# Lengths and variances by token, first loads in order of need, and new instruction orders in a two-stack transformer kernel

## The chip, the cores and the metric

One Trainium2 chip, all 8 of its cores. Each core runs the same program on its own data and exchanges nothing with the others. The time is device microseconds (us) of the slowest core, from the program's first instruction to its last, as the median of several runs. The profile is of one execution and shows the slowest core of it (core 3 here).

## The reference

Input `x` is 4 sequences of 512 tokens with 128 features. Three stages follow one another:

```python
x = x + 0.5 * ffn(layernorm(x))      # "stack" 1: six layers
x = x + attn(layernorm(x))           # one full softmax attention, 128 features wide
x = x + 0.5 * ffn(layernorm(x))      # stack 2, same weights as stack 1
```

`ffn` is itself a transformer. Each of its six layers does

```python
q, k, v = split(shift_tokens(x) @ Wqkv)            # 16 heads of 64
q = l2norm(q) * q_scale;  k = l2norm(k) * k_scale  # l2norm: t / max(|t|, 1e-12)
q, k = rotary(q), rotary(k)                        # with a position-dependent scale
sim = 8 * q @ k.T   # windows of 32 tokens, each sees itself and the window before
x = softmax(masked sim) @ v @ Wo + x
xn = layernorm(shift_tokens(x)) * g + b
x = (a * gelu(gate)) @ W2 + b2 + x                 # a, gate = split(xn @ W1 + b1)
```

`shift_tokens` takes the upper half of the features from the token before. Everything is float32; only the projections to q, k and v run in a faster float32 form, with weights and inputs split into a high and a low part (three products for one).

## The kernel before, in words

**Layout.** Features lie on the 128 partitions, tokens along the free dimension. X is the state, Z the working state of a stack. A core holds a whole sequence (512 tokens) in stack 1 and in the attention. In stack 2 it computes fewer and fewer tokens, since two cores share a sequence.

**Steps and units.** A stack is 12 *steps*: six layers times two chunks of tokens. In stack 1 each step has 256 tokens (2 *tiles* of 128). In stack 2 the steps with an even number have 256 (the first) or 224 tokens, also 2 tiles, and the others have 128, 1 tile. So 18 steps have 2 tiles and 6 have 1. Each step has 4 *units* of 4 heads, which makes 96 units: 72 of 2 tiles and 24 of 1.

**One unit** runs through all engines:

- TensorE (PE) projects keys and queries (`project`, L499 to L502) and, between them, values (`some_values`, L533 to L535).
- ScalarE (ACT) squares both (`square`, L856); VectorE (DVE) multiplies them with the rotary tables (L1115); GpSimd (POOL) adds the terms (L1344, L1351).
- `lengths` (PE, through `sum_to_rows`, L449) sums the squares of a head. The stationary operand is the constant `head_sel` (128x32), the squares stream past it. The sums come out as *rows*: each strip of 32 PSUM partitions holds one window of 32 tokens, and each head is repeated 8 times.
- `clamp_lengths` (DVE, L1160), `guess_lengths` (ACT: L880 logarithm, L883 exponential) and `root_lengths` (DVE: L1014, L1017, L1019) make 1/length of 128x128 such values (2 tiles). `queries_by_token` (DVE transpose, L1177) turns the queries' part so that POOL can use it (`scale_scores`, L1329).
- `spread_keys` (PE, through `spread`, L439) spreads the keys' 1/length over the features, with the constant `row_sel` (four 128x128 matrices) as stationary operand. `normalise_keys` (DVE, L1140) multiplies, and four DMAs on the SP queue (L384) lay the keys into `khat`.
- `scores` (PE, L562 mask, L573), maxima and subtraction (DVE, L1097, L1105), scaling (POOL, L1329), exponential (ACT, L874), row sums (DVE, L1071, L1074), normalising (POOL, L1336), transpose (DVE, L1083), placing into a band (ACT, L834 to L850; DVE, L1151), `heads` (PE, L593, L598), `project_heads` (PE, L611).

**The end of a step** is a layer norm (`centre` L621 and L623, `variance` L449, `guess_deviations`, `root_variances`, `spread_rstd` L439, `scale_by_rstd`, `affine`), then the feed-forward part (`gates` and `ups` L653, `hide` L1212, `down` L680, `finish` L1220). Three layer norms of the whole state (`layer_norm`) stand ahead of the stacks and the attention.

**Order.** Nothing is scheduled by a tool. Each engine has a function `body` that lists, by hand, what it does in one step; `u - 2` in it is the unit two before the step's first. Work of about three units is in flight. The engines wait for each other on semaphores, and each one works off its list strictly in order.

**The beginning.** SP issues all loads at once. `consts_in` counts seven of them, the last being the whole rotary table (2 MB); DVE's `consts_cast` and the first split of weights wait for it.

## Time and profile before

| | before |
|---|---|
| median of 3 runs | 1051.88 us (1048.24 to 1053.08) |
| the profiled execution | 1049.13 us |
| its span on the slowest core (core 3) | 1047.3 us |
| spans of the 8 cores | 1038.1 to 1047.3 us |
| PE, matmul | 891.7 us busy (85%) |
| DVE | 759.2 us (72%) |
| ACT | 734.9 us (70%) |
| POOL | 483.3 us (46%) |
| instructions | 35793 |

The span is what the trace shows of that execution, 1.8 us less than its time. A float32 matmul stands in the trace as two instructions (so the 16 matmuls of one `lengths` are 32). A PE group's length includes the drain of its last matmul; what the group takes from the next one is the distance between the two starts. In the trace's forms, `128*32 128x64` is a stationary operand of 128x32 past which 64 columns stream.

### The profile page before, as it was taken

To read this page: it belongs to the slowest core of one execution; us is meant where nothing else is said; L and a number is where in the kernel's file an instruction comes from. 1 tells how busy PE (TensorE), PEld (TensorE's weight loads), DVE (VectorE), ACT (ScalarE), POOL (GpSimd) and SP (SyncE) were. 2 spreads that over 40 slices of the span, in tenths; PEclk is the share of its full clock that TensorE was granted. 3 is DMA by queue.
4 is the path that set the end of the run, shared out by engine and by line. 5 is a ranking of instruction groups with operands and counts; after the bars stand their busy time and mean duration, and the time that the engine had idled before them with its cause. 6 is when DMAs were issued, how large, how long until landed. Compare 5 with 4: busy or idle time off the path is not lost.

```text
span 1047.3 us, 35793 instructions; the slowest of 8 cores (1038.1 to 1047.3 us)
## 1 busy us (share of the span) xinstructions
PE 891.7 (85%) x13808; PEld 721.9 (69%) x13808; DVE 759.2 (72%) x1861; ACT 734.9 (70%) x1744; POOL 483.3 (46%) x463
## 2 busy tenths in 40 slices
PE   2789989999999999999767689898888998999985
PEld 1677767777777777777644467777777776777774
DVE  2688878888888888888524486786886876867861
ACT  2468768878788787777633257787778876777763
POOL 4355536446546556545400154555544544554420
PEclk9889999999999999999868689999999999989995
DMA  8131132123113113213400013231131131131100
GB/s 248 24 100 43 49 94 56 46 69 82 39 44 99 53 42 97 60 32 100 144 0 1 8 36 85 56 97 43 41 101 51 39 91 52 40 103 42 40 14 10
DMA packets 71639, 64.68 MB, mean 62 GB/s; under 512 B 33584, under 2 KB 59952, under 8 KB 71216
## 3 DMA queue, kind: packets, MB, share of 16 engines
q1 hardware_dynamic: 71472, 62.40, 21.4%
q8 instruction: 112, 1.84, 0.8%
q14 instruction: 55, 0.45, 0.2%
HBM read 37.67 MB, written 0.18 MB: 36 GB/s over the span
## 4 chain that ended last, share of the span: by engine, by line
PE 32%; ACT 20%; DVE 16%; issue 15%; DMA 8%; SPq 5%; POOL 3%; DVEq 0%; ACTq 0%; POOLq 0%
DMA khat<-k_normed 7%; ACT band L850 5%; PE psum L653 5%; PE psum L439 5%; SPq L384 4%; ACT band L834 4%; PE psum L573 3%; PE psum L449 3%; DVE q_terms L1115 3%; PE psum L598 3%; PE psum L680 3%; DVE row_sum L1071 2%; ACT squares L856 2%; PE psum L499 1%; ACT probs L874 1%
## 5 line engine op out<-in xcount | busy, mean ns | idle before, releaser
L1329 POOL TENSOR_TENSOR probs<-probs,inv_q 128x512 f32<-128x512 f32 (+1 forms) x96 | 91.0, 948 | 209.7 <-DVE probs L1105 209.7
L1336 POOL TENSOR_TENSOR probs<-probs,inv_sum 128x512 f32<-128x512 f32 (+1 forms) x96 | 89.8, 936 | 182.9 <-DVE inv_sum L1074 182.9
L1351 POOL TENSOR_TENSOR q_rotated<-q_terms 128x512 f32<-128x512 f32 (+2 forms) x96 | 106.8, 1113 | 110.0 <-DVE q_terms L1115 109.3
L834 ACT ACTIVATE band<-probs_t 32x256 f32<-32x256 f32 (+1 forms) x288 | 109.3, 380 | 45.3 <-DVE probs_t L1083 41.2
L499 PE MATMUL psum<-xs,wqk_split 128*128 128x256 f32 (+2 forms) x384 | 123.8, 322 | 18.1 <-POOL wv_split L1315 11.9
L1115 DVE SCALAR_TENSOR_TENSOR k_terms<-psum,vecs,rotary 128x512 f32<-128x512 f32 (+2 forms) x192 | 118.6, 659 | 19.4 <-ACT squares L856 19.3
L573 PE MATMUL psum<-khat,q_rotated 64*32 64x128 f32 x5216 | 102.5, 281 | 35.3 <-DMA khat<-k_normed 31.6
L439 PEld LDWEIGHTS psum<-inv_rows,row_sel 128*128 128x128 f32 x768 | 97.4, 195 | 33.5 <-DVE inv_rows L1019 29.8
L502 PE MATMUL psum<-xs,wqk_split 128*128 128x256 f32 (+2 forms) x384 | 113.3, 295 | 6.3 <-DVE xs L1035 6.3
L1115 DVE SCALAR_TENSOR_TENSOR q_terms<-psum,vecs,rotary 128x512 f32<-128x512 f32 (+2 forms) x192 | 118.0, 656 | 0.7 <-ACT squares L856 0.4
L856 ACT ACTIVATE squares<-psum 128x512 f32<-128x512 f32 (+2 forms) x192 | 96.4, 523 | 31.1 <-PE psum L502 29.9
L439 PE MATMUL psum<-inv_rows,row_sel 128*128 128x64 f32 (+1 forms) x768 | 103.2, 278 | 16.3 <-DVE inv_rows L1019 16.3
L573 PEld LDWEIGHTS psum<-khat,q_rotated 64*32 64x32 f32 x5216 | 76.2, 108 | 55.1 <-issue 39.6
L1344 POOL TENSOR_TENSOR k_rotated<-k_terms 128x512 f32<-128x512 f32 (+2 forms) x96 | 106.4, 1108 | 16.5 <-DVE k_terms L1115 15.7
L850 ACT ACTIVATE band<-probs_t 32x256 f32<-32x256 f32 (+1 forms) x288 | 109.5, 380 | 3.4
L598 PE MATMUL psum<-band,V 128*64 128x128 f32 (+2 forms) x1344 | 109.2, 297 | 2.8 <-ACT band L850 0.4
L500 PE MATMUL psum<-xs,wqk_split 128*128 128x256 f32 (+2 forms) x384 | 111.2, 290 | 0.0
L611 PE MATMUL psum<-heads_out,wo 128*128 128x256 f32 (+2 forms) x384 | 97.9, 382 | 3.3 <-ACT heads_out L811 3.3
L880 ACT ACTIVATE log_norm<-norm 128x128 f32<-128x128 f32 (+1 forms) x96 | 28.4, 296 | 97.0 <-DVE norm L1160 95.5
L499 PEld LDWEIGHTS psum<-xs,wqk_split 128*128 128x128 f32 x384 | 77.5, 202 | 26.6 <-issue 24.3
L598 PEld LDWEIGHTS psum<-band,V 128*64 128x64 f32 x1344 | 80.8, 141 | 15.5 <-ACT band L850 7.9
L1071 DVE TENSOR_REDUCE row_sum<-probs 128x8 f32<-128x512 f32 (+1 forms) x96 | 59.2, 616 | 35.5 <-ACT probs L874 34.9
(134 smaller groups left out, 1978.5 us busy)
## 6 DMA issues: line engine op xcount, KB each, us to landing
khat<-k_normed SPq DMA_DIRECT2D x208, 64.0 KB, 2.0
wqk<-w_qk_dram SPq DMA_DIRECT2D x48, 256.0 KB, 3.5
wv<-w_v_dram SPq DMA_DIRECT2D x12, 512.0 KB, 5.2
wo<-w_o_dram SPq DMA_DIRECT2D x12, 512.0 KB, 5.0
khat<-k_normed SPq DMA_DIRECT2D x80, 56.0 KB, 2.0
rotary<-rot_dram SPq DMA_DIRECT2D x2, 2048.0 KB, 10.8
w<-w_dram SPq DMA_DIRECT2D x12, 341.0 KB, 3.7
khat<-khat SPq DMA_DIRECT2D x48, 64.0 KB, 2.6
```

The costliest lines, as they stand in the source:

```text
L439: last = mm(by_window[:, 0:tiles_of(q), q, :], row_sel[:, q, :], rows[:, 0:tiles_of(q) * WIN], start=True, stop=True)
L499: mm(out, high, xs[:, 0, 0:TOK[n]], start=True, stop=False)
L500: mm(out, low, xs[:, 0, 0:TOK[n]], start=False, stop=False)
L502: last = mm(out, high, xs[:, 1, 0:TOK[n]], start=False, stop=True)
L573: last = mm(bank.rearrange("p (i j s) -> p i j s", i=2, s=2 * WIN)[:, :, j, :], q_rotated[rows, w % 2, ab, WIN * i:WIN * (i + 1)], khat[ro ...
L598: last = mm(p_heads[rows_out[hh], pair, P * j:P * j + wide], V[:, m % 3, j, feats[hh]], band[:, j, 2 * pair + hh, 0:wide], start=(j == 0 a ...
L834: last = run(band[rows, 0:nj, :, WIN * q:WIN * (q + 1)].rearrange("p j h t -> p h j t"), by_head(w)[rows, :, 0:nj, 1, :], ACT.Copy)
L850: last = run(band[WIN * (q - 1):WIN * q, 0:nj, :, WIN * q:WIN * (q + 1)].rearrange("p j h t -> p h j t"), by_head(w)[rows, :, 0:nj, 0, :], ...
L856: run(squares[:, qk, :, 0:TOK[w // GROUPS]], bank[:, :, 0:TOK[w // GROUPS]], ACT.Square).then_inc(squared, 1)
L1115: last = v.scalar_tensor_tensor(out=dst[:, half::2, 0:TOK[n]], in0=src[:, half, 0:TOK[n]].unsqueeze(1).to_broadcast([P, 2, TOK[n]]), scala ...
L1344: tt(k_rotated[:, :, 0:t], k_terms[:, 0::2, 0:t], k_terms[:, 1::2, 0:t], ALU.add).then_inc(k_rot, 1)
L1351: tt(q_rotated[:, w % 2, :, 0:t], q_terms[:, 0::2, 0:t], q_terms[:, 1::2, 0:t], ALU.add).then_inc(q_rot, 1)
```

## The change

Line numbers of the new kernel are about 10 to 75 higher; `lengths` is L555, `spread_keys` L566, `sum_by_token` L446, `spread_by_token` L453 in it.

1. *Lengths by token.* POOL adds the two squared halves (`add_squares`, a new operation, twice a unit). Then the sums of squares are the stationary operand and four columns of `head_sel` stream: 4 matmuls for 2 tiles. The result has tokens on the partitions and one column for each head, 128x16 for 2 tiles instead of 128x128. The transpose `queries_by_token` goes.
2. *Spreading by token.* `spread_keys` takes one head's column, repeated 32 times, as stationary operand (128x32) and streams the identity: one matmul of 128 columns for each head and tile, each into its own strip of 32 partitions. `row_sel` and its load go.
3. *The same for layer norms*: `sum_by_token` gives one column a tile, `spread_by_token` one matmul a tile. The three layer norms of the state run in two halves.
4. *Loads.* X and the rotary table come in halves, the loads stand in another order, `roles` and `attn_w` come last; the mask is cast after the first queries; two of the six weight parts are split later, beside units.
5. *Orders* of all five engines are laid anew.

```diff
+            def sum_by_token(sums, part, t):
+                for j in range(-(-t // P)):
+                    m = min(P, t - P * j)
+                    last = mm(sums[0:m, j:j + 1], part[:, P * j:P * j + m], mean_w[:, 0:1], start=True, stop=True)
+                return last
+
+            def spread_by_token(bank, rows, t):
+                for j in range(-(-t // P)):
+                    m = min(P, t - P * j)
+                    last = mm(bank[:, P * j:P * j + m], rows[0:m, j:j + 1].to_broadcast([m, P]), identity[0:m, 0:m],
+                              start=True, stop=True)
+                return last
...
             def lengths(w):
-                pe.wait_ge(squared, 2 * w + 2)
...
-                for qk in range(2):
-                    last = sum_to_rows(pL[:, qk * CTL * WIN:(qk * CTL + tl) * WIN], head_sel[:],
-                                       [squares[:, qk, half, :] for half in range(2)], tl)
+                for a in range(2):
+                    pe.wait_ge(sq_added, 2 * w + 1 + a)
+                    for j in range(TL[n]):
+                        m = rows_in(n, j)
+                        last = mm(pL[0:m, 1 - a, j, :], square_sums[:, 1 - a, P * j:P * j + m], head_sel[:, 0:GH],
+                                  start=True, stop=True)
                 last.then_inc(summed, 1)
...
             def spread_keys(w):
                 pe.wait_ge(rooted, w + 1)
-                need(pe, k_norm, w)
-                spread(inv_rows[:, 1, :], p_ksp, lambda q: with_window(w // GROUPS, q)).then_inc(spread_k, 1)
+                for j in range(TL[n]):
+                    m = rows_in(n, j)
+                    for h in range(GH):
+                        last = mm(p_ksp[HALF * h:HALF * (h + 1), P * j:P * j + m],
+                                  inv_norm[0:m, w % 2, 1, j, h:h + 1].to_broadcast([m, HALF]), identity[0:m, 0:m],
+                                  start=True, stop=True, skip_group_check=True)
+                last.then_inc(spread_k, 1)
...
@@ scalar, square_keys and square_queries @@
-                need(act, summed, w)
+                need(act, sq_added, 2 * w)
...
@@ vector @@
-            def queries_by_token(w):
...
-                v.transpose(inv_q[:, w % 2, :, :].rearrange("p j r -> p (j r)")[:, 0:used], inv_rows[:, 0, 0:used])\
-                    .then_inc(q_turned, 1)
+            centre_state(0)
+            cast_constants()
+            scale_state(0)
...
@@ gpsimd @@
+            def add_squares(w, qk):
+                t = TOK[w // GROUPS]
+                need(pool, summed, w)
+                tt(square_sums[:, qk, 0:t], squares[:, qk, 0, 0:t], squares[:, qk, 1, 0:t], ALU.add).then_inc(sq_added, 1)
...
@@ sync @@
-            for dst, src in ((X[:], x_t), (row_sel[:].rearrange("p q m -> p (q m)"), spread_sel)):
-                sp.dma_start(dst, src).then_inc(state_in, 16)
-            for dst, src in ((vecs[:], vec), (head_sel[:], sel), (identity[:], ident), (mask_in, mask),
-                             (role[:], roles), (attn_w[:].rearrange("p a m -> p (a m)"), a_w)):
-                sp.dma_start(dst, src).then_inc(consts_in, 16)
-            sp.dma_start(rotary[:], rot).then_inc(consts_in, 16)
-            for part in (0, 1, V_LOAD, 2, 3, O_LOAD, UP_LOAD, DOWN_LOAD):
+            for c in range(2):
+                sp.dma_start(X[:, chunk(c)], x_t[:, chunk(c)]).then_inc(state_in[c], 16)
+            sp.dma_start(identity[:], ident).then_inc(consts_in, 16)
+            load_layer(0, 0)
+            for dst, src in ((vecs[:], vec), (head_sel[:], sel)):
+                sp.dma_start(dst, src).then_inc(consts_in, 16)
+            sp.dma_start(rotary[:, :, chunk(0)], rot[:, :, chunk(0)]).then_inc(rot_first[0], 16)
+            load_layer(0, 1)
+            sp.dma_start(mask_in, mask).then_inc(mask_loaded, 16)
+            for part in (V_LOAD, 2, 3):
                 load_layer(0, part)
+            sp.dma_start(rotary[:, :, chunk(1)], rot[:, :, chunk(1)]).then_inc(rot_first[1], 16)
...
@@ tensor, body: one line of the table before and after @@
-                unit(some_values, u, 0)
                 unit(heads, u - 3)
                 unit(lengths, u)
+                unit(some_values, u, 0)
+                unit(keys, u + 1)
```

**PE, the first unit, from its last projection to the spreading of its keys.** Before:

```order
L502 MATMUL psum<-xs,wqk_split 128x256 [waits xs_low]
L533 MATMUL psum<-wv_split,xs 128x512 [waits xs_low,w_low]
L534 MATMUL psum<-wv_split,xs 128x512
L535 MATMUL psum<-wv_split,xs 128x512
L449 MATMUL psum<-squares,head_sel 32x64 [waits squared]
L449 MATMUL psum<-squares,head_sel 32x64 x15
```

And now:

```order
L512 MATMUL psum<-xs,wqk_split 128x256 [waits xs_low]
L555 MATMUL psum<-head_sel,square_sums 128x4 [waits sq_added]
L555 MATMUL psum<-head_sel,square_sums 128x4
L555 MATMUL psum<-head_sel,square_sums 128x4 [waits sq_added]
L555 MATMUL psum<-head_sel,square_sums 128x4
L543 MATMUL psum<-wv_split,xs 128x512 [waits xs_low,w_low]
```

The 16 matmuls are 4, wait for POOL's two sums instead of ACT's squares, and stand ahead of the values; the values and the next unit's keys now lie between them and `spread_keys`.

**POOL, in the second step, in the new kernel** (L1377 is `add_squares`; L1418 and L1411 are the rotations, L1396 and L1403 the two scalings of probabilities, L1366 a split of weights):

```order
L1403 TENSOR_TENSOR probs<-probs,inv_sum 128x512 [waits sums_inverted]
L1366 TENSOR_TENSOR wqk_split<-wqk,wqk_split 128x512 [waits w_high]
L1418 TENSOR_TENSOR q_rotated<-q_terms 128x512 [waits scored,q_prod]
L1396 TENSOR_TENSOR probs<-probs,inv_norm 128x512 [waits rooted,shifted]
L1377 TENSOR_TENSOR square_sums<-squares 128x256 [waits summed,squared] x2
L1403 TENSOR_TENSOR probs<-probs,inv_sum 128x512 [waits sums_inverted]
L1411 TENSOR_TENSOR k_rotated<-k_terms 128x512 [waits k_norm,k_prod]
```

The two additions stand between the two scalings of the probabilities: while one waits for its squares, the scaling behind it waits too.

**DVE, the beginning.** Before, with the casts behind the loads of `consts_in` and ahead of `xs`:

```order
L1023 TENSOR_TENSOR V<-X,psum 128x512 [waits n_mean,consts_set,state_in]
L999 SCALAR_TENSOR_TENSOR ln_newton<-ln_guess 128x128 [waits n_guessed]
L1002 SCALAR_TENSOR_TENSOR ln_newton<-psum,ln_newton 128x128 [waits ln_newtoned]
L1005 SCALAR_TENSOR_TENSOR ln_rows<-ln_newton,ln_guess 128x128 [waits ln_newtoned]
L1027 TENSOR_TENSOR Z<-V,psum 128x512 [waits n_spread]
L1278 CAST identity<-identity 128x128 [waits consts_in]
L1279 CAST mask<-V 128x1536
```

And now (L1071 to L1075 are the casts that stay there; L1088, `xs`, follows):

```order
L1054 TENSOR_TENSOR V<-X,psum 128x256 [waits n_mean]
L1071 CAST identity<-identity 128x128 [waits consts_in]
L1072 MEMSET centre_w 64x128
L1073 MEMSET centre_w 64x128
L1074 TENSOR_TENSOR centre_w<-identity,mean_w 64x128
L1075 TENSOR_TENSOR centre_w<-identity,mean_w 64x128
L1034 SCALAR_TENSOR_TENSOR psum<-psum,ln_guess 128x2 [waits n_guessed]
```

The small constants are made between the two waits of the norm, the mask is no longer cast ahead of `xs`, and each Newton step works on 2 columns instead of 128.

## Rows read from the trace of the kernel before

**Rows 1.** The page, busy time (share of the span) and instructions of each engine.
```profile
PE 891.7 (85%) x13808; PEld 721.9 (69%) x13808; DVE 759.2 (72%) x1861; ACT 734.9 (70%) x1744; POOL 483.3 (46%) x463
```

**Rows 2.** Windows: stretch, its length, busy PE, PEld, DVE, ACT, POOL (instructions), clock, DMA, GB/s.
```profile
0.00:26.90 26.90, 5.57 (x20) 2.98 (x20) 8.16 (x17) 6.85 (x12) 13.22 (x13) 1.00 0.78 242
...
267.30:509.20 241.90, 222.87 (x3711) 180.46 (x3710) 202.50 (x450) 194.92 (x439) 132.55 (x115) 1.00 0.24 65
...
661.70:1017.40 355.70, 316.90 (x5202) 265.42 (x5201) 271.29 (x761) 272.36 (x702) 170.99 (x187) 0.97 0.21 58
```

**Rows 3.** Timeline of PE in stack 1: start, length, group.
```profile
313.00 0.69 PE L449 MATMUL psum<-squares,head_sel 128*32 128x64 f32 x32
313.62 0.39 PE L562 MATMUL psum<-mask,identity 128*128 128x256 bf16 x2
...
316.51 1.10 PE L439 MATMUL psum<-inv_rows,row_sel 128*128 128x64 f32 x8 [0.52 <-DVE inv_rows L1019]
317.43 0.37 PE L499 MATMUL psum<-xs,wqk_split 128*128 128x256 f32 x1
...
328.45 1.20 PE L598 MATMUL psum<-band,V 128*64 128x160 f32 x16
329.59 0.70 PE L449 MATMUL psum<-squares,head_sel 128*32 128x64 f32 x32
...
339.65 1.10 PE L439 MATMUL psum<-ln_rows,row_sel 128*128 128x64 f32 x8
340.69 0.69 PE L449 MATMUL psum<-squares,head_sel 128*32 128x64 f32 x32
```

**Rows 4.** Timeline of PE in a step of one tile (stack 2).
```profile
701.09 0.49 PE L449 MATMUL psum<-squares,head_sel 128*32 128x32 f32 x32
701.51 0.39 PE L562 MATMUL psum<-mask,identity 128*128 128x256 bf16 x2
...
703.54 1.08 PE L439 MATMUL psum<-inv_rows,row_sel 128*128 128x32 f32 x8 [0.58 <-DVE inv_rows L1019]
704.46 0.30 PE L499 MATMUL psum<-xs,wqk_split 128*128 128x128 f32 x1
```

**Rows 5.** Groups by line and form: busy us, mean ns of one | idle before, releaser.
```profile
L1019 DVE SCALAR_TENSOR_TENSOR inv_rows<-newton,psum 128x128 f32<-128x128 f32 x72 | 20.7, 287 | 2.5
...
L1344 POOL TENSOR_TENSOR k_rotated<-k_terms 128x256 f32<-128x256 f32 x24 | 17.5, 727 | 3.1 <-DVE k_terms L1115 3.0
...
L1177 DVE STREAM_TRANSPOSE inv_q<-inv_rows 128x64 f32<-128x64 f32 x72 | 16.9, 234 | 0.6
...
L1074 DVE RECIPROCAL inv_sum<-row_sum 128x8 f32<-128x8 f32 x72 | 14.6, 203 | 2.5
```

**Rows 6.** Timeline of the beginning, and L1035 again at 470 us.
```profile
17.38 0.23 DVE L1278 CAST identity<-identity 128x128 bf16<-128x128 f32 x1 [4.40 <-DMA rotary<-rot_dram]
...
24.02 2.84 DVE L1035 TENSOR_TENSOR xs<-Z,xs 64x256 fp32r<-64x256 f32 x2 [3.64 <-ACT xs L794]
...
26.91 0.58 PE L502 MATMUL psum<-xs,wqk_split 128*128 128x256 f32 x1 [1.98 <-DVE xs L1035]
...
470.25 0.85 DVE L1035 TENSOR_TENSOR xs<-Z,xs 64x256 fp32r<-64x256 f32 x2
```

**Rows 7.** DMA issues of the beginning: size, median us from issue to landing.
```profile
rotary<-rot_dram SPq DMA_DIRECT2D x1, 2048.0 KB, 12.9
```

**Rows 8.** Timeline around the third layer norm of the state.
```profile
579.75 1.13 PE L455 MATMUL psum<-X,mean_w 128*128 128x512 f32 x2 [1.84 <-DVE X L1296]
...
587.68 0.42 ACT L785 ACTIVATE xs<-Z 64x256 fp32r<-64x256 f32 x1 [3.87 <-DVE Z L1027]
```

**Rows 9.** Timeline of the last step's layer norm.
```profile
1036.43 1.91 PE L439 MATMUL psum<-ln_rows,row_sel 128*128 128x32 f32 x8 [1.35 <-DVE ln_rows L1005]
```

**Rows 10.** Waits over the whole span: who waited for whom, us, times, longest.
```profile
POOL probs L1329 <- DVE probs L1105: 209.7, 96, 6.1
...
PE psum L439 <- DVE inv_rows L1019: 16.3, 37, 1.2
```

More of the change, by code:

```diff
@@ L684, in body @@
             def body(n, u, unit, step):
-                unit(heads, u - 4)
-                step(spread_rstd, n - 2)
-                unit(lengths, u - 1)
+                step(down, n - 2)
                 unit(scores, u - 2)
-                step(gates, n - 2)
-                step(ups, n - 2)
-                step(down, n - 2)
                 unit(spread_keys, u - 1)
@@ L1248, in body @@
[L1248 to L1258 removed]
                 unit(sum_rows, u - 3)
+                step(scale_by_rstd, n - 2)
@@ L1284, in _ @@
+                unit(subtract_max, u + 1)
+                step(root_variances, n - 1)
+                unit(normalise_keys, u + 2)
+                unit(place_own, u)
+            for c in range(2):
+                dve.wait_ge(state_in[c], 16)
+            centre_state(0)
+            cast_constants()
+            scale_state(0)
             dve.wait_ge(cleared, CLEARED)
```

466 lines of the change are left out of this document (250 added, 216 removed).

## The prediction

> **What bounds the kernel now.** I read the page's busy times first [rows 1]: PE leads with 85%, but DVE (72%) and ACT (70%) are close, and POOL has half its time free. A mean over the span hides three kinds of stretches, so the windows come next [rows 2]. In the first 26.9 us PE works for 5.6 us: a load bounds it. From 267.3 to 509.2 us, six full steps, PE is busy for 222.9 of 241.9 us (92%), DVE for 84%, ACT for 81%, POOL for 55%: a step takes 40.3 us and PE is its bound, with 3.2 us of gaps. From 661.7 to 1017.4 us, five pairs of a 224-token and a 128-token step, PE is at 89%, and 39 us are gaps, 7.8 us a pair: here the chain between engines shares the bound. The timeline of PE gives what a group takes from its neighbour, start to start [rows 3, 4]; these distances, not the printed lengths, are my prices. Last, the waits [rows 10] say where PE stands still in a unit: 16.3 us in all for the keys' 1/length.
>
> **The beginning.** Before, the first product of high and low parts starts at 26.91 us [rows 6]. DVE had finished the state's norm at 13 us and then waited until 17.38 us for the rotary table, 2 MB that took 12.9 us to land [rows 6, 7], with the first weights queued behind it. Now 0.6 MB stand ahead of what the first projection needs; at the 242 GB/s of this window [rows 2] that is 2.6 us of transfers, so the norm sets the start. It ended at 13 us (17.38 less the wait of 4.40), halves take some 2 us off, the casts moved into it put some back: Z at 11 to 12 us, `xs` 1 us later. Its low part took 2.84 us for two instructions beside POOL's splits, and 0.85 us at 470 us beside none [rows 6]; so the first full product comes at 13 to 15 us, 12 to 14 us earlier. POOL still has the splits of the values' weights ahead of its first additions, which I price at one split, 1 to 2 us. Term: **-12 us**, bounds -8 and -14.
>
> **PE, a unit of 2 tiles.** Before: `lengths` 313.62 - 313.00 = 0.62 us, `spread_keys` 317.43 - 316.51 = 0.92 us for 8 instructions, 0.115 us each [rows 3]; together 1.54 us. After, `lengths` is 4 matmuls, 8 instructions, each with a 128x128 stationary operand and 4 columns. The nearest row is `spread`'s 0.115 us, the same operand with 64 columns: 8 x 0.115 = 0.92 us. The bounds: nothing shows that fewer columns would cost more; if the load of the operand hid behind other work, only the columns would be left, at worst 8 x 0.019 = 0.15 us (0.62/32, a 32-wide operand with 64 columns). `spread_keys` is 8 matmuls, 16 instructions, operand 128x32, 128 columns, each in its strip. The nearest row is `heads`, L598, a 128x64 operand in two strips: 329.59 - 328.45 = 1.14 us for 16 of 144 columns on average, 0.071 us each [rows 3]; scaled to 128 columns and four strips 0.071 x 128/144 / 2 = 0.032 us, 0.51 us in all. Upper bound: strips that do not run beside each other, 16 x 0.115 = 1.84 us. Sum 1.43 instead of 1.54 us, -0.11 us; 72 units: -8 us.
>
> **A unit of 1 tile.** Before 701.51 - 701.09 = 0.42 and 704.46 - 703.54 = 0.92 us [rows 4]: the row layout paid for four windows however short the tile. After 4 x 0.115 + 8 x 0.032 = 0.72 us, -0.62 us; 24 units: -15 us.
>
> **The norm of a step.** `spread_rstd` took 340.69 - 339.65 = 1.04 us [rows 3]; after, 4 instructions (2 in a 1-tile step) at about 0.12 us, 0.5 (0.25). `variance` goes from 8 narrow instructions, 0.16 us at 0.019, to 4 (2) wide ones, 0.46 (0.23) us. Net -0.24 us in 18 steps, -0.7 us in 6: -4 us and -4 us.
>
> The Trainium skill (TensorE: Matmul & The Clock Gate, section LDWEIGHTS) says that loading a stationary operand takes its number of columns over 1.2 GHz, whatever its rows; by that the 8 loads would be an estimated 0.85 us and the columns nothing, which is against this swap of operands, as the squares now are the wide operand. The 0.115 us of a 128-wide operand with only 64 columns agrees; with the page's 0.107 us the sum would be about 4 us lower.
>
> So PE gives back 12 us in 2-tile steps, which I take whole since PE bounds them, and 19 us in 1-tile steps, of which I take 60%, -11.5 us: the pair has 7.8 us of gaps that other engines set, and shorter PE groups partly make them longer. Terms **-12 and -11.5 us**.
>
> **DVE and ACT.** Five small DVE operations a unit (four of 128x128 at 0.287 us, a transpose of 0.234 us) become four of 16 columns, nearest row 0.203 us for 8 columns [rows 5]: 1.38 to 0.81 us, -0.57 us. ACT's logarithm and exponential shrink alike. Neither engine bounds the step, so the work itself counts nothing; but the chain from `lengths` to `spread_keys` gets shorter, and PE now has values and keys to do between them where it had less. PE's 16.3 us of waits for it [rows 10] should partly go. I take a third, and nothing else from the new orders: **-6 us**, bounds +10 and -30.
>
> **POOL.** Two additions a unit, 128x256, nearest row 0.727 us for as many elements [rows 5]: 1.45 us a unit, about 125 us over the kernel (less in short units). In the steady window POOL goes from 5.5 to 7.0 us of a 10 us unit. It is hidden as long as the additions find POOL idle: POOL waited 209.7 us for the subtraction of maxima alone [rows 10]. If that cover is gone, each unit pays up to 0.73 us. In PE's order the length sums of a unit's first pair of projections follow after one `heads` (1.14 us), where values stood in between too. The key half's square and addition run beside the queries' projection and are there in time, the query half's only just. SP gets no new DMA in a step; its four key DMAs stand behind the same waits, and it loses one load at the start.
>
> **Norms of the state and the drain.** The third one takes 587.68 - 579.75 = 7.93 us [rows 8]. Its centring, squaring and scaling show at half length, and the first half's spreading starts while the second half's root is made: -2 us; two of them (the first is in the beginning): -4 us. In the last step `spread_rstd` took 1.91 us with PE at its low clock [rows 9]; a quarter of the instructions leaves 0.5 us, -1.4 us, and about -1 us at the end of stack 1. Term **-6.4 us**.
>
> **Sum.** -12 - 12 - 11.5 - 6 - 6.4 = -47.9 us, from 1049.1 us of the profiled execution to 1001. The median of the runs lies 2.8 us above it: **1004 us**.
>
> **The rivals.**
>
> *POOL comes into the way (A).* The additions stand between squares and sums on the path of every unit, and between the two scalings in POOL's order. If that costs 0.31 us a unit, not half of one addition, the steady gain of 29.5 us is gone and the beginning, the norms and the drain are left: -18.4 us, 1033 us. For it: DVE, ACT and PE are so evenly loaded that small delays are not absorbed. Against: the 45% of the steady window that POOL is idle.
>
> *POOL also holds DVE up (B).* L1035, with both inputs in SBUF, took 1.42 us each beside POOL's work and 0.43 us without [rows 6]; PE waits for it at the head of every step. If two in three such pairs met an addition, 24 steps would lose 16 us more: 1050 us, no change. The Trainium skill (SBUF — State Buffer, section SBUF: two separate sides) has it that a VectorE operation with two SBUF inputs and a GpSimd operation take a shared port pair as a lock for their whole length, which is this mechanism; the two rows agree with it. By that rule a busier POOL does this more often. Against: the old norms and Newton steps had such operands too, and the new ones keep one of them in PSUM.
>
> *The other engines give back as well (C).* If the order, and not PE's work alone, set the step, then DVE's relief shows in the period: 4 x 0.57 = 2.3 us in each of 12 steps of stack 1, some 1.9 us in each of stack 2, -50 us in the steady part instead of -29.5: 983 us.
>
> *Slower (D): the four strips of `spread_keys` do not run beside each other.* The place is one group a unit on PE, a stationary operand made of one repeated column. At 0.115 us each, 2-tile units lose 1.84 - 0.51 = 1.33 us against my sum, 96 us, and 1-tile units 0.66 us, 60% of it 9.5 us: 1109 us. It decides from 0.071 us an instruction on, two strips in parallel instead of four: there 0.039 us more on some 1270 instructions takes the 48 us back. Against: in `heads` two strips do run side by side, and in the old `lengths` four, at 0.019 us each [rows 3].
>
> A change that does not do what it says I see nowhere: the order shows the 16 matmuls as 4 and the transposes gone.
>
> **How the numbers follow.** About 0.5%, 5 us, is what a measurement of this kernel can tell from no change. Forecast 0.57, A 0.18, C 0.12, B 0.06, D 0.07. Faster is forecast, A and C: 0.87; the same is B: 0.06; slower is D: 0.07. The range leaves out B and D (0.13) and the outer part of C: 976 to 1038. Its lower end is my sum with `lengths` 0.26 us a unit cheaper (19 us, a third of the way to its lower bound) and -15 us for the waits instead of -6; its upper end is A with 4 us less from the beginning.
>
> **What would show it.** The first full product at 13 to 15 us. L555's group at 0.8 to 1.0 us and L566's at 0.45 to 0.6 us, start to start, at the full clock; L566 near 0.9 or more would be D's case. A steady step of 39 us (40.3 before), a 224 and 128 pair of about 67 us (355.7/5 = 71 before). POOL near 610 us busy, DVE near 700. PE's waits for POOL's sums small, below 10 us; if they are above 25 us, A holds. L1088 at 0.43 us, not longer; the state norms at 6 us. A period above 40 us or below 38 us would make the prediction wrong, whatever the beginning does.

## The result, and the profile after

| | before | after |
|---|---|---|
| median of 5 runs | 1051.88 us (1048.24 to 1053.86) | 1001.19 us (994.76 to 1042.41) |
| ratio, 95% interval | | 0.9516 (0.9483 to 0.9548) |
| the profiled execution | 1049.13 us | 999.25 us |
| its span, slowest core | 1047.3 us | 997.5 us (core 3) |

The change makes the kernel 4.8% faster; 1004 us was predicted. In some executions the cores of one die show a lower granted clock and the time is some per cent longer (1042.41 us here): every ratio leaves these out, while the times beside it are medians of all runs. The distance of the two spans is 49.8 us. The ends of the steps (the starts of `finish`, L1220 before and L1275 after) say where it lies:

| stretch | before | after | difference |
|---|---|---|---|
| start to the end of the first step | 101.91 | 89.09 | -12.8 |
| ten further steps of stack 1 | 407.30 | 393.35 | -14.0 |
| last step of stack 1 | 37.54 | 37.79 | +0.3 |
| attention, state norms, first step of stack 2 | 114.95 | 107.98 | -7.0 |
| the other steps of stack 2 | 382.43 | 366.05 | -16.4 |
| the rest | 3.2 | 3.2 | 0 |

This is core 3 of both kernels. On the median of the eight cores the first step's end comes 11.8 us earlier, the ten further steps give 10.5 us and the other steps of stack 2 give 23.2, so the split between the two stacks differs by several us from core to core.

The page of the new kernel answers to [rows 1]:

```profile
PE 873.9 (88%) x11774; PEld 697.1 (70%) x11774; DVE 711.8 (71%) x1780; ACT 722.0 (72%) x1753; POOL 598.8 (60%) x655
```

DVE lost 47 us (forecast 59) and POOL gained 116 us (forecast 127). PE's busy time fell by 18 us only, and its share rose. The same stretches as in [rows 2] (columns as there: length, busy PE, PEld, DVE, ACT, POOL, clock, DMA, GB/s):

```profile
0.00:26.90 26.90, 14.15 (x57) 11.63 (x61) 9.85 (x30) 9.01 (x20) 15.98 (x16) 1.00 0.78 232
...
247.00:482.40 235.40, 220.92 (x3278) 176.44 (x3276) 189.73 (x426) 191.68 (x439) 164.65 (x162) 1.00 0.25 68
628.20:967.30 339.10, 304.61 (x4222) 248.22 (x4220) 254.31 (x720) 266.10 (x701) 212.35 (x266) 0.95 0.23 61
```

Six steady steps take 235.4 instead of 241.9 us. The shortest take 39.04 us, again and again (39.8 us before); such an exact repetition at a full clock suggests that a fixed sequence of operations sets the period. Five pairs take 339.1 instead of 355.7 us.

**What PE's groups cost now.** PE's timeline, for [rows 3], and of a step of one tile, for [rows 4]:

```profile
292.98 1.20 PE L555 MATMUL psum<-head_sel,square_sums 128*128 128x4 f32 x8 [0.72 <-POOL square_sums L1377]
294.04 0.48 PE L543 MATMUL psum<-wv_split,xs 128*128 128x512 f32 x1
...
305.12 0.64 PE L566 MATMUL psum<-identity,inv_norm 128*32 128x128 f32 x16
305.69 0.39 PE L509 MATMUL psum<-xs,wqk_split 128*128 128x256 f32 x1
...
314.85 0.36 PE L446 MATMUL psum<-mean_w,ln_sq 128*128 128x1 f32 x2
315.07 0.36 PE L509 MATMUL psum<-xs,wqk_split 128*128 128x256 f32 x1
...
316.58 0.60 PE L453 MATMUL psum<-identity,ln_rows 128*128 128x128 f32 x4
316.95 0.47 PE L543 MATMUL psum<-wv_split,xs 128*128 128x512 f32 x1
...
673.11 0.71 PE L555 MATMUL psum<-head_sel,square_sums 128*128 128x4 f32 x4
673.68 0.31 PE L509 MATMUL psum<-xs,wqk_split 128*128 128x128 f32 x1
...
677.59 0.43 PE L566 MATMUL psum<-identity,inv_norm 128*32 128x128 f32 x8
677.95 0.33 PE L509 MATMUL psum<-xs,wqk_split 128*128 128x128 f32 x1
```

Start to start, as before the change: `lengths` takes 294.04 - 292.98 = 1.06 us (0.62 before), `spread_keys` 305.69 - 305.12 = 0.57 (0.92), together 1.63 instead of 1.54 us. In a unit of 1 tile it is 0.57 + 0.36 = 0.93 instead of 1.34 us. Added up over the six steady steps (each start to the next, less the waits), `lengths` took 11.0 us more, `spread_keys` 7.1 and the norms 2.7 us less: the groups that the change rewrites took 1.2 us more together, where 4 us less were forecast. PE's busy time as a whole fell from 222.87 to 220.92 us, mostly since the projections, which no edit touches, took 3 us less. What shrank is PE's gaps, from 19.0 to 14.5 us in six steps (241.90 - 222.87 and 235.40 - 220.92); some of what still counts as work is waiting too.

**A wait that is not listed as one.** `lengths` (L555) waits twice in each group, for POOL's first sum and, after four instructions, for the second. PE's timeline for the fifth instruction alone, POOL's for the two additions, and PE's for a group whose sums were both ready (their additions ended at 267.10 and 270.87 us):

```profile
292.11 1.41 POOL L1377 TENSOR_TENSOR square_sums<-squares 128x256 f32<-128x256 f32 x2
293.57 0.27 PE L555 MATMUL psum<-head_sel,square_sums 128*128 128x4 f32 x1
...
271.94 0.95 PE L555 MATMUL psum<-head_sel,square_sums 128*128 128x4 f32 x8
```

The second addition ends at 293.52 us and the fifth instruction starts 0.05 us behind it, 0.27 us after the fourth; the other instructions follow each other by 0.10 to 0.13 us. In 18 of the 24 groups of the six steps it is so, 2.8 us in all. The drain of the fourth matmul covers the time, so it counts as busy and no wait is listed. In the other six groups the eight instructions take 0.87 to 0.98 us, near the 0.92 forecast.

**The waits**, for [rows 10] (us in all, times, longest):

```profile
POOL probs L1396 <- DVE probs L1158: 207.3, 93, 6.5
POOL square_sums L1377 <- ACT squares L885: 125.0, 52, 64.7
ACT log_norm L910 <- DVE norm L1217: 70.6, 69, 3.4
...
PE psum L555 <- POOL square_sums L1377: 33.3, 59, 5.0
...
PEld psum L566 <- DVE inv_norm L1230: 14.4, 44, 0.9
```

PE now waits for POOL's sums, 33.3 us in all without the covered waits just shown, which the prediction named as the mark of rival A (above 25 us). Yet A's time did not come.

**The beginning**, for [rows 6]: timeline of all engines.

```profile
7.83 0.23 DVE L1071 CAST identity<-identity 128x128 bf16<-128x128 f32 x1 [2.19 <-DMA head_sel<-sel_dram]
...
10.01 0.17 DVE L1034 SCALAR_TENSOR_TENSOR psum<-psum,ln_guess 128x2 f32<-128x2 f32 x1
...
13.35 0.85 DVE L1088 TENSOR_TENSOR xs<-Z,xs 64x256 fp32r<-64x256 f32 x2
...
14.26 0.58 PE L512 MATMUL psum<-xs,wqk_split 128*128 128x256 f32 x1
...
17.86 1.15 ACT L831 ACTIVATE wv_split<-wv 128x512 fp32r<-128x512 f32 x2 [3.05 <-DMA wv<-w_v_dram]
18.92 1.06 ACT L885 ACTIVATE squares<-psum 128x512 f32<-128x512 f32 x2
...
21.80 1.87 PE L555 MATMUL psum<-head_sel,square_sums 128*128 128x4 f32 x8 [5.04 <-POOL square_sums L1377]
```

The first full product comes at 14.26 us, 12.65 us earlier. But behind it ACT stands 3.05 us in front of the values' weights, with finished keys waiting to be squared, POOL splits after ACT, and PE waits 5.04 us for the first sums. The keys of the second unit start 9.7 us earlier than before (24.95 against 34.66 us).

**The third norm of the state** answers to [rows 8]; PE's first row of it and ACT's `xs` behind it:

```profile
551.60 1.13 PE L462 MATMUL psum<-X,mean_w 128*128 128x256 f32 x4 [1.91 <-DVE X L1346]
...
557.81 0.42 ACT L812 ACTIVATE xs<-Z 64x256 fp32r<-64x256 f32 x1 [2.89 <-DVE Z L1065]
```

It takes 6.21 instead of 7.93 us, PE's mean clock in it being 0.75 instead of 0.58; how much of the 1.7 us is the clock's isn't separated. The last step's spreading takes 0.80 us where [rows 9] show 1.91.

### The profile page after: what moved, and what is told of

Its sections match the earlier page's. It is cut to its first block, busy times and chain, and to the rows that moved or that the text cites. A ratio compares the mean times of both kernels' runs of the same rounds, so it can differ in the third digit from the quotient of the medians.

```text
span 997.5 us, 31857 instructions; the slowest of 8 cores (982.6 to 997.5 us)
## 1 busy us (share of the span) xinstructions
PE 873.9 (88%) x11774; PEld 697.1 (70%) x11774; DVE 711.8 (71%) x1780; ACT 722.0 (72%) x1753; POOL 598.8 (60%) x655
## 4 chain that ended last, share of the span: by engine, by line
issue 42%; POOL 41%; PE 6%; ACT 4%; DVE 3%; DMA 2%; SPq 1%; POOLq 0%; DVEq 0%; ACTq 0%
POOL square_sums L1377 10%; POOL q_rotated L1418 9%; POOL k_rotated L1411 7%; POOL probs L1396 6%; POOL probs L1403 5%; POOL wqk_split L1366 3%; PE psum L671 2%; ACT band L879 1%; DMA wv<-w_v_dram 1%; PE psum L698 1%; POOL wv_split L1366 1%; DVE probs_t L1136 1%; ACT band L863 1%; PE psum L555 1%; ACT squares L885 1%
## 5 line engine op out<-in xcount | busy, mean ns | idle before, releaser
L1396 POOL TENSOR_TENSOR probs<-probs,inv_norm 128x512 f32<-128x512 f32 (+1 forms) x96 | 91.1, 948 | 207.3 <-DVE probs L1158 207.3
L1377 POOL TENSOR_TENSOR square_sums<-squares 128x256 f32<-128x256 f32 (+2 forms) x192 | 121.5, 647 | 125.5 <-ACT squares L885 125.0
L555 PEld LDWEIGHTS psum<-head_sel,square_sums 128*128 128x128 f32 (+1 forms) x672 | 89.2, 191 | 55.1 <-issue 37.1
L555 PE MATMUL psum<-head_sel,square_sums 128*128 128x4 f32 (+1 forms) x672 | 96.9, 251 | 34.7 <-POOL square_sums L1377 33.3
L509 PE MATMUL psum<-xs,wqk_split 128*128 128x256 f32 (+2 forms) x384 | 120.9, 315 | 2.7 <-ACT xs L819 1.9
L591 PE MATMUL psum<-khat,q_rotated 64*32 64x128 f32 x5216 | 104.6, 286 | 16.8 <-DMA khat<-k_normed 16.8
L512 PE MATMUL psum<-xs,wqk_split 128*128 128x256 f32 (+2 forms) x384 | 110.8, 289 | 1.3 <-DVE xs L1088 1.3
L510 PE MATMUL psum<-xs,wqk_split 128*128 128x256 f32 (+2 forms) x384 | 110.1, 287 | 0.0
L1418 POOL TENSOR_TENSOR q_rotated<-q_terms 128x512 f32<-128x512 f32 (+2 forms) x96 | 107.8, 1123 | 2.5 <-DVE q_terms L1170 2.4
L1403 POOL TENSOR_TENSOR probs<-probs,inv_sum 128x512 f32<-128x512 f32 (+1 forms) x96 | 89.8, 935 | 32.5 <-DVE inv_sum L1127 32.5
L1411 POOL TENSOR_TENSOR k_rotated<-k_terms 128x512 f32<-128x512 f32 (+2 forms) x96 | 106.5, 1110 | 0.2
```

What stands on the lines that cost most here:

```text
L509: mm(out, high, xs[:, 0, 0:TOK[n]], start=True, stop=False)
L555: last = mm(pL[0:m, 1 - a, j, :], square_sums[:, 1 - a, P * j:P * j + m], head_sel[:, 0:GH], start=True, stop=True)
L591: last = mm(bank.rearrange("p (i j s) -> p i j s", i=2, s=2 * WIN)[:, :, j, :], q_rotated[rows, w % 2, ab, WIN * i:WIN * (i + 1)], khat[ro ...
L1377: tt(square_sums[:, qk, 0:t], squares[:, qk, 0, 0:t], squares[:, qk, 1, 0:t], ALU.add).then_inc(sq_added, 1)
L1396: tt(by_head, by_head, inv.unsqueeze(3).to_broadcast([P, GH, tl, 2 * WIN]), ALU.mult).then_inc(scaled, 1)
L1403: tt(probs[:, 0:used, :], probs[:, 0:used, :], inv_sum[:, 0:used].unsqueeze(2).to_broadcast([P, used, 2 * WIN]), ALU.mult).then_inc(normed, 1)
```

## The experiments

Twelve kernels ran. Of each the ratio to the kernel before stands here with its 95% interval; "against the new kernel" is the difference from 0.9516, times 1048 us. The half widths of both ratios make it uncertain by 5 to 8 us.

The theories: **W**, PE's work bounds the steady step, as the prediction has it. **O**, the new orders give the gain. **C**, the shorter chain between the lengths and the roots gives it. **L**, which took shape after the first runs, a loop through several engines sets the period.

### Orders and computation apart

```diff
# orders_old: the new computation, each body as before; on POOL
+                unit(add_key_squares, u)
+                unit(add_query_squares, u)
                 unit(rotate_queries, u)
# orders_new: the computation, loads and beginning of before, each body as after; on DVE
                 unit(root_lengths, u)
+                unit(queries_by_token, u)
```

> The new computation (lengths, spreading and variances by token, new loads) with the five instruction orders of before; the two additions of squares stand on POOL just ahead of the rotations, since the old order has no place for them. In the new kernel's steady steps PE's groups take as long in all as before (221.9 us in six steps against 222.0) and the gaps between them fell from 19.1 to 13.2 us. Theory O (the new orders give the steady gain by filling the gaps): the steady gain of some 37 us is lost for the larger part, 1022 to 1045 us. Rival C (the shorter chain from the lengths to the spread keys gives it, whatever the order): the gain stays, 1000 to 1010 us. Between them: both count.

> The computation, loads and beginning of before with the five instruction orders of after (without the additions; the transpose of the queries' 1/length stands right behind their roots). Theory O: the steady part gains 20 to 37 us, 1015 to 1032 us. Rival C: little or nothing, 1042 to 1055 us. If the two changes need each other, this one and the kernel with new computation and old orders both stay above 1035 us.

| | time, us | ratio | a steady step of stack 1 | a pair |
|---|---|---|---|---|
| before | 1050.56 | 1 | 40.3 | 71.1 |
| `orders_new` | 1066.57 | 1.0129 (1.0061 to 1.0197) | 40.3 | 74.3 |
| `orders_old` | 1221.87 | 1.166 (1.1606 to 1.1713) | 50.0 | 85.1 |
| after | 1001.19 | 0.9516 (0.9483 to 0.9548) | 39.2 | 67.8 |

Both theories fall, in their simple form: the new orders without the new computation lose 1.3% (0.6 to 2.0), none of it in the steady steps of stack 1, and the new computation in the old orders loses 17%. Neither part gains alone. Waits of `orders_old`:

```profile
PE psum L555 <- POOL square_sums L1377: 144.0, 85, 4.1
```

Windows of its steady stretch (length, busy PE, PEld, DVE, ACT, POOL, clock, DMA, GB/s):

```profile
257.73:508.00 250.27, 211.35 (x2738) 164.05 (x2737) 158.67 (x356) 159.12 (x365) 139.40 (x137) 0.90 0.21 55
```

POOL's additions stand in the old order where PE needs them at once, and PE, idle for 39 of 250 us, got a mean clock of 0.90 (between its levels of 1.2 and 2.4 GHz), so that its groups took longer as well. The next run tells how much of the loss is that of the two additions.

### The additions away

```diff
 def lengths(w):      # orders_old_pe and sums_on_pe
-    pe.wait_ge(sq_added, 2 * w + 1 + a)
+    pe.wait_ge(squared, 2 * w + 1 + a)
...
-    last = mm(pL[0:m, 1 - a, j, :], square_sums[:, 1 - a, P * j:P * j + m], head_sel[:, 0:GH],
-              start=True, stop=True)
+    for half in range(2):
+        last = mm(pL[0:m, 1 - a, j, :], squares[:, 1 - a, half, P * j:P * j + m], head_sel[:, 0:GH],
+                  start=(half == 0), stop=(half == 1))
```

> The kernel with the new computation and the orders of before came at 1222 us, with 144 us of PE's waits for POOL's sums. This one is the same, but without POOL's additions: PE adds the two squared halves itself by accumulating two matmuls (8 matmuls, 16 instructions of 128x128 operand and 4 columns a unit, some 0.13 us each, about 1.1 us more a unit of 2 tiles than the new kernel). Theory S (the additions behind POOL's scalings in the old order are the loss): it falls back to 1222 less 140 plus 90, 1060 to 1110 us or below, and PE's waits for the squares are under 20 us. Rival: the old orders themselves don't bear tokens on the partitions (values and keys not between sums and spreading), then it stays above 1150 us.

> The new kernel and its orders, but PE adds the two halves itself (16 instead of 8 instructions a unit, 1.1 us more in a unit of 2 tiles, 0.55 in one of 1), and POOL's additions are gone (1.45 us less of POOL's time a unit). If PE bounds the step: 72 x 1.1 + 24 x 0.55 = 92 us slower, less the 33 us of waits for POOL, 1060 us. If POOL's detour or POOL's order holds the step at 39.0 us: 1005 to 1030 us. If POOL alone bounds: faster than 1000 us.

`orders_old_pe`: 1071.14 us, ratio 1.0233 (1.0185 to 1.0281). Theory S holds: without the additions the old orders come back by 151 us, and PE's waits for squares are 0.6 us in all. Still 2.3% slower than before: PE's sums take 43.1 us in six steps where the old ones took 15.0, and a steady step takes 42.4 us.

`sums_on_pe`: 1030.63 us, ratio 0.9819 (0.9759 to 0.988), 32 us slower than the new kernel. It differs from `orders_old_pe` in the five orders alone, and so the two give the cleanest price of the orders: 1.0233 against 0.9819, 43 us, where the same orders cost the old computation 1.3%. That orders and computation work together is shown by these four kernels. Windows of five steps:

```profile
253.71:458.62 204.91, 200.83 (x2900) 165.75 (x2898) 159.68 (x356) 158.54 (x365) 109.15 (x94) 0.98 0.24 66
```

Here PE is busy for 98% and has next to no gaps left. POOL's additions are worth having, although PE waits for them; they spare PE 0.7 us a unit (1.80 against 1.06 to 1.08) for 1.45 us of an engine that is idle a third of the time. The expectation for a bound PE took 1.1 us and so came out 30 us too high. No group waits for sums here, and the 16 instructions take 0.112 us each; eight of them would be 0.90 us. That the eight of the new kernel take 1.06 is for the larger part the covered wait for POOL's second sum.

### What a microsecond is worth on each engine

```diff
# pe_more: the spreading of the keys' 1/length twice
-                for j in range(TL[n]):
+                for j in 2 * list(range(TL[n])):
# pool_more: one addition more a unit, its result unused
+                if qk:
+                    tt(pad[:, 0:t], squares[:, qk, 0, 0:t], squares[:, qk, 1, 0:t], ALU.add)
# dve_on: an idle write ahead of the clamp; dve_off: the same line at the head of key_products
+                v.memset(pad[:, 0:2 * TOK[w // GROUPS]], 0.0)
```

> The new kernel with the spreading of the keys' 1/length done twice on PE (16 more instructions, 0.57 us more a unit of 2 tiles, 0.29 in one of 1; 48 us in all). If PE bounds the steady step, 40 to 48 us slower, 1041 to 1050 us, and a step takes 41.3 us instead of 39.0. If another engine's order bounds it (PE has 1.2 to 2.2 us of gaps a step): under 25 us.

> The new kernel with one addition of squares more on POOL a unit (0.73 us in a unit of 2 tiles, 0.4 in one of 1, 62 us in all), ahead of the addition of the queries' squares, on the way to the lengths. If POOL's 30% of free time hides it: 0 to 8 us. If the additions are on PE's path: 30 to 62 us, with PE's wait for the sums growing from 33 us to over 70 us.

(The added operation stands ahead of the keys' sum, not of the queries' as this says; both are on the way to the lengths.)

> The new kernel with an idle write of 512 columns on DVE (256 in a unit of 1 tile; 0.3 to 0.55 us) right ahead of the clamp of the lengths, inside the chain from the lengths to the roots. Theory L: it lengthens the loop in every unit, 25 to 50 us. Rival (each engine's own work counts, DVE has 19% free): 0 to 10 us.

> The same idle write, but right ahead of the products of the keys, where DVE stands idle for 0.8 us in many units, waiting for ACT's squares. Theory L: half or less of what the write costs inside the chain, 0 to 20 us. If DVE's work as such counted, both would cost the same.

| | added, us (by its rows) | time, us | ratio | against the new kernel | of what was added |
|---|---|---|---|---|---|
| `pe_more` | 36 | 1012.12 | 0.9649 (0.96 to 0.9697) | +14 | 0.4 |
| `pool_more` | 61 | 1065.92 | 1.0145 (1.0076 to 1.0213) | +66 | 1.1 |
| `dve_on` | 40 | 1022.11 | 0.974 (0.9699 to 0.9782) | +24 | 0.6 |
| `dve_off` | 40 | 1015.01 | 0.9638 (0.9586 to 0.9689) | +13 | 0.3 |

The additions come from the rows of each kernel: `pe_more`'s second round adds 0.43 us in a unit of 2 tiles (4.04 instead of 2.33 us a step), not the 0.57 expected, and half of it, estimated, in one of 1 tile; POOL's addition is 0.72 us, the write on DVE 0.485 (0.272 in a unit of 1 tile).

W falls: PE, busy for 94% of the steady stretch, gives 0.4 of what was added. POOL, busy for 70% of it, gives all of it, and PE's waits for its sums grow from 33.3 to 67.0 us, near the 70 expected: idle time of an engine is no cover for an operation that stands on the way. The same write on DVE costs twice as much inside the chain from lengths to roots as beside it (the ratios are 0.0102 apart, their half widths 0.004 and 0.005). Windows of five steps of `pe_more`, and of four of `pool_more`:

```profile
250.44:449.58 199.14, 191.89 (x3060) 155.95 (x3058) 158.08 (x356) 159.05 (x365) 136.76 (x135) 1.00 0.26 68
```

```profile
271.84:448.94 177.10, 163.31 (x2186) 129.71 (x2184) 126.50 (x284) 127.88 (x292) 120.47 (x124) 0.89 0.23 59
```

A step of `pe_more` takes 39.8 us in the mean, 0.6 more than 39.2, and 39.5 at the shortest, 0.5 more than 39.04, for 1.7 us of work. One of `pool_more` takes 44.3 us in the mean, 5.1 more for 4 x 0.72 = 2.9 us. The rest is with PE's mean clock, 0.89 here: PE waited longer, its clock fell, and its own links of the loop grew. The two are not separated.

A loop can be read in the timeline of the new kernel (all engines, two units of one step):

```profile
329.38 0.68 DVE L1158 TENSOR_TENSOR probs<-psum,row_max 128x512 f32<-128x512 f32 x1
...
330.14 1.06 POOL L1396 TENSOR_TENSOR probs<-probs,inv_norm 128x512 f32<-128x512 f32 x1 [4.03 <-DVE probs L1158]
331.16 1.42 POOL L1377 TENSOR_TENSOR square_sums<-squares 128x256 f32<-128x256 f32 x2
332.04 1.21 PE L555 MATMUL psum<-head_sel,square_sums 128*128 128x4 f32 x8 [0.30 <-POOL square_sums L1377]
...
333.28 0.17 DVE L1217 TENSOR_SCALAR norm<-psum 128x16 f32<-128x16 f32 x1
333.49 0.22 ACT L910 ACTIVATE log_norm<-norm 128x16 f32<-128x16 f32 x1 [0.47 <-DVE norm L1217]
...
335.86 0.17 DVE L1230 SCALAR_TENSOR_TENSOR inv_norm<-newton,psum 128x16 f32<-128x16 f32 x1
336.15 0.69 DVE L1150 TENSOR_REDUCE row_max<-psum 128x8 f32<-128x512 f32 x1
336.88 0.69 DVE L1158 TENSOR_TENSOR probs<-psum,row_max 128x512 f32<-128x512 f32 x1
...
337.64 1.06 POOL L1396 TENSOR_TENSOR probs<-probs,inv_norm 128x512 f32<-128x512 f32 x1 [0.34 <-DVE probs L1158]
...
339.39 1.42 POOL L1377 TENSOR_TENSOR square_sums<-squares 128x256 f32<-128x256 f32 x2 [0.69 <-ACT squares L885]
```

DVE subtracts the maxima; POOL, which had waited 4.03 us for that, scales, and only then adds the squares of another unit; PE sums; DVE clamps, ACT takes logarithm and exponential, DVE makes the roots, and behind them in DVE's order stands the next subtraction. Only the order of POOL and DVE ties the scores of one unit to the lengths of another. That this loop sets 39.04 us is argued, not shown: no run took the tie away. That `dve_on` costs more than `dve_off` agrees with it. Two things speak against its being the whole of it. The last row has the next unit's additions waiting 0.69 us for ACT's squares, when the scaling had ended; of the four units of a step, the second and the fourth (1.9 to 2.1 us) wait so. And a loop through every unit would pay `dve_on`'s write in full, 1.9 us a step, where its shortest steps are 39.84 us, 0.8 more. What else shares the period stays open.

### Half the additions

```diff
 def lengths(w):
+    pe.wait_ge(squared, 2 * w + 2)
+    for j in range(TL[n]):
+        for half in range(2):
+            mm(pL[0:m, 0, j, :], squares[:, 0, half, P * j:P * j + m], head_sel[:, 0:GH], start=(half == 0), stop=(half == 1))
+    pe.wait_ge(sq_added, w + 1)
...
 gpsimd, body: add_key_squares stays, add_query_squares goes
```

> The new kernel, but POOL adds the halves of the keys' squares alone; for the queries PE adds them by accumulating (4 more instructions of 0.13 us in a unit of 2 tiles, 0.5 us, against 0.73 us less on POOL ahead of the lengths). Runs so far: PE's added work costs 0.25 to 0.3 of its length, POOL's costs all of it and more. Theory L (the steady step is a loop through POOL's scaling and additions, PE's lengths, the roots, the scores and DVE's subtraction): the loop gets shorter by up to 0.7 us a unit, PE's work longer by 0.5; 985 to 1000 us. Rival (PE is at its bound as well, its 1.2 us of free time a step are too few): 1005 to 1015 us.

1005.55 us, ratio 0.9582 (0.9544 to 0.962): 7 us slower, with 5 us of uncertainty. Its shortest steps take 38.8 us, 0.2 less than 39.04, for 2.9 us less of POOL's work a step; others take 39.6 to 41.1 us, with PE busy for 97% of a window of nearly five steps:

```profile
287.00:480.00 193.00, 187.07 (x2786) 152.33 (x2784) 154.51 (x350) 155.18 (x360) 121.20 (x113) 0.99 0.25 65
```

The time falls where the rival has it. POOL's work and order (39.04 us) and PE's own work (220.9/6 = 36.8 us and the gaps that it can't fill) nearly meet in the new kernel.

### The beginning

```diff
# loads_old: SP's loads in the order of before
-            sp.dma_start(identity[:], ident).then_inc(consts_in, 16)
-            load_layer(0, 0)
...
+            for c in range(2):
+                sp.dma_start(rotary[:, :, chunk(c)], rot[:, :, chunk(c)]).then_inc(rot_first[c], 16)
+            for part in (0, 1, V_LOAD, 2, 3, O_LOAD, UP_LOAD, DOWN_LOAD):
+                load_layer(0, part)
# early_squares: ACT squares the first keys, then splits the values' weights; POOL adds, then splits
+                if w == 0:
+                    for part in V_PARTS:
+                        split_high(0, part)
...
-            cast_constants()
             scale_state(0)
+            cast_constants()
```

> The new kernel with SP's loads issued in the order of before (constants, mask, roles and the attention's weights first, then both halves of the rotary table, then the weights); everything else, halves and the place of the casts too, as in the new kernel. If the order of loads makes the earlier start (first full product at 14.3 instead of 26.9 us): 8 to 12 us slower, 1009 to 1013 us, with the first full product at 22 to 27 us. Rival: DVE's casts no longer behind the rotary table make it, and the order of loads is worth 0 to 3 us.

> The new kernel, but in the beginning ACT squares the first unit's keys ahead of the splits of the values' weights (and POOL adds them ahead of its splits), and DVE's small casts stand behind the scaling of the state's first half. In the new kernel ACT stood 3.05 us in front of the values' weights with finished keys waiting, and the first lengths came at 21.8 us. If that stretch is on the path to the end: 2 to 5 us faster, 996 to 999 us. Rival: PE then waits for the values' weights instead, 0 us.

`loads_old`: 1014.78 us, ratio 0.9674 (0.9631 to 0.9717), 17 us slower. Its timeline:

```profile
20.58 0.63 ACT L826 ACTIVATE wqk_split<-wqk 128x512 fp32r<-128x512 f32 x1 [14.62 <-DMA wqk<-w_qk_dram]
...
21.63 0.17 DVE L1029 SCALAR_TENSOR_TENSOR psum<-psum,ln_guess 128x2 f32<-128x2 f32 x1 [14.45 <-ACT ln_guess L765]
...
25.87 0.58 PE L507 MATMUL psum<-xs,wqk_split 128*128 128x256 f32 x1
```

The first full product stands at 25.87 us, where 22 to 27 was expected. The tables issued ahead, 2 MB of them the rotary table's, hold the first weights back, and ACT, whose order has the split ahead of the norm's guess, holds the norm back with them. The first step ends 7.8 us later (median of the 8 cores, 96.7 against 88.9 us); that much is the order of loads. The rest of the 17 us comes later, in steps of 42.2 us at a mean clock of 0.81 on the slowest core. Two of the eight cores had that clock from 100 to 220 us, the six others 0.99 or 1.00. The loads aren't needed for that: in `after_again`, the new kernel unchanged, the slowest core has a mean clock of 0.81 from 247.9 to 332.2 us, with PE busy for 83.3 of these 84.3 us, and steps of 41.6 and 42.7 us.

`early_squares`: 1002.57 us, ratio 0.9556 (0.9502 to 0.9611). The first sums are on PE at 16.80 us, 5 us earlier, and the first step ends 4.0 us earlier (median of the cores, 84.9 us), as expected. At the end nothing of it can be measured: the time is that of the slowest of eight cores, and their clocks spread the spans (982.6 to 997.5 us in the new kernel's profiled execution) by more than 4 us. Neither better nor worse.

### The new kernel once more

> The new kernel once more, unchanged, on this chip beside the three others: 997 to 1004 us.

999.14 us, ratio 0.9515 (0.9468 to 0.9562).

## Why the prediction came out, and where its steps failed

**The time** was 1004 us predicted, 1001.19 measured; the sum against the span was -47.9 us, the traces give -49.8. That the two lie so close is partly luck: the terms for the steady steps, 12 us for PE's work and 6 us for its waits, came out wrong in opposite directions (some -6 and -13.5 us, if all 18 of the 2-tile steps did as the six measured).

**The beginning**, -12 us: 12.8 at the first step's end, of which about 1 is already the shorter step. The first full product at 14.26 us lies within 13 to 15. The cost of the values' splits (1 to 2 us taken) was 3 to 5: the 12.65 us of the first product were 9.7 at the second unit's keys. `loads_old` gives the order of loads 7.8 us of it.

**PE's work in 2-tile steps**, -12 us: in six steps, where the term has -4, the rewritten groups took 1.2 us more and PE's whole busy time fell by 2.0. `lengths` took 1.06 us, just above the 0.8 to 1.0 named. The price of an instruction was right: the groups that find both sums ready take 0.87 to 0.98 us. What the term left out is the wait for POOL's second sum inside the group, 0.16 us in 18 groups of 24. By the rule of the Trainium skill (TensorE: Matmul & The Clock Gate, LDWEIGHTS) the 8 loads are an estimated 0.85 us; the 0.87 us of the shortest of these groups agree. `spread_keys` took 0.57 us against 0.51, and four strips did run side by side: rival D is out. The norms gave more than was taken, 2.7 us in six steps instead of 1.4.

**That PE bounds the 2-tile steps**, for which the prediction took this term whole: this step failed in its reason. `pe_more` gives PE's work 0.4 of its length. 92% busy was read as a bound; POOL's work, at 70%, costs its full length, so POOL's place in the chain counts for more, with PE close under its own bound.

**The chain's waits**, -6 us: this is where most of the steady gain came from. PE's gaps fell by 4.5 us in six steps, three times as much in 18 if the others did alike. Rival C had this mechanism (the order, not PE's work, sets the step). Its period of 38 us was not reached; that POOL's additions, a new link in the same chain, kept it from that is argued, as `half_pool`, with half of them, still takes 38.8 us.

**1-tile steps**, -11.5 us: PE's units gave 0.41 us instead of 0.62. The pair came at 67.8 us where 67 was forecast; with 16.6 us for five pairs the steady part of stack 2 is about right. Here too `lengths` has a covered wait (0.11 us in 16 of the 24 groups).

**POOL**: busy 598.8 us (610 forecast), and hidden, as the prediction has it, only in the sense that the period fell all the same. The mark set for rival A, over 25 us of PE's waits for the sums, was met (33.3, of them 5.0 in the first unit) and A was still wrong: a new wait that takes the place of others costs only what it has more than they. But A's price was right where it bites: `pool_more` pays for each addition in full.

**Rival B**, DVE held up by POOL, cost nothing here, but not because the mechanism is absent. None of the 392 `xs` operations of the new kernel's eight cores runs beside a POOL operation: the order of POOL keeps them apart, and the two of a step take 0.85 us as at 470 us before [rows 6]. In `pool_more` some do meet. Its timeline, and the same place in the new kernel:

```profile
643.21 1.57 POOL L1414 TENSOR_TENSOR k_rotated<-k_terms 128x512 f32<-128x512 f32 x1
643.38 1.56 DVE L1089 TENSOR_TENSOR xs<-Z,xs 64x128 fp32r<-64x128 f32 x2
```

```profile
590.90 0.58 DVE L1088 TENSOR_TENSOR xs<-Z,xs 64x128 fp32r<-64x128 f32 x2
```

Beside the rotation the two operations take 1.56 instead of 0.58 us and end 0.15 us after it. That is what the shared port pair of the Trainium skill (SBUF — State Buffer, SBUF: two separate sides) would do, a lock held for a whole instruction, and the trace agrees. A new order of POOL can bring B's cost back.

**State norms and drain**, -6.4 us: 1.7 us for the third norm where 2 were taken, with PE at a higher mean clock than before, 1.1 of 1.4 in the last step. The last step of stack 1 gave nothing on core 3 (+0.3).

## What to carry to other kernels

When several engines are between 70% and 95% busy and a step repeats to a hundredth of a microsecond, take no engine's busy time for the bound: add a known cost to each in turn and see what it is worth. A change of computation and the orders laid for it can each lose alone (+17% and +1.3% here) and win together, so a new operation is judged by its place in its engine's order first, and by its length second. Where a group of matmuls waits a second time in its middle, compare the starts of its instructions with the end of what it waits for: the list of waits can be silent about it. In a beginning, put the loads in the order in which the first consumers stand, and look for in-order engines that wait for a late load with ready work behind it; whether 4 us won there show at the end depends on how far the cores' clocks spread.

## What the runs showed of the hardware

- A stationary operand of 128x128 with 4 columns takes 0.112 us an instruction in a group without waits (`sums_on_pe`). The 1.06 us of eight in the new kernel hold a wait of 0.16 us that the drain of a matmul covers.
- Four strips of a 128x32 operand with 128 columns run side by side: 0.036 us an instruction. The same spreading by a 128x128 operand with 64 columns took 0.109 in the kernel before.
- A DVE operation with both inputs in SBUF (`xs`) is held up beside a POOL operation: 1.56 us for two of 128 columns instead of 0.58 (`pool_more`), and 2.84 us for two of 256 instead of 0.85 in the beginning before [rows 6].
- In `pool_more` all eight cores had a mean clock of 0.874 to 0.903 over the run, in `orders_old` 0.844 to 0.862, in the new kernel 0.937 to 0.955, and the cost came back larger than it was put in. Longer waits on PE go with the lower clock here; but a core can have 0.81 with PE busy all the time (`loads_old`, `after_again`), so the cause isn't settled.
